# The affine step of both token norms: eight ScalarE activations in place of three VectorE operations

### What is the reference?

```python
def _ln_t(v, eps=1e-05):
    m = jnp.mean(v, axis=-1, keepdims=True)
    s = jnp.var(v, axis=-1, keepdims=True)
    return (v - m) / jnp.sqrt(s + eps)
...
x = x + _L0_conv_ref(_gn(x), ...)
t = _to_tokens(x)
t = t + _L1_attn_ref(_ln_t(t))
t = t + _L1_ffn_ref(_ln_t(t), ...)
```

### What was edited?

VectorE no longer subtracts the mean from the tokens nor multiplies them by the reciprocal root. It forms the per-token bias, minus mean times reciprocal root, and ScalarE writes the normalised tokens with one activation for each of the eight token slots, with that bias and the reciprocal root as scale per partition. For `v1` the activation reads the 64 channels twice and writes 128 columns. TensorE waits for each slot by itself before its transpose, where it waited for halves. The logarithm, the exponential and the three small products on 128x8 stay. The list of semaphores and the allocation of `ln_nb` in place of `ln_x` are left out of the diff.

```diff
-            def layer_norm(i):
+            def layer_norm(i, src, dst, name, copies):       # ScalarE
                 act.wait_ge(s["ln_var"], i + 1)
                 act.activation(ln_l[:], ln_v[:], ACT.Ln).then_inc(s["ln_act"], 1)
                 act.wait_ge(s["ln_act"], 2 * i + 1)
                 act.activation(ln_r[:], ln_l[:], ACT.Exp, scale=-0.5).then_inc(s["ln_act"], 1)
+                act.wait_ge(s["ln_ready"], i + 1)
+                for j in range(J):
+                    act.activation(dst[:, j, :].rearrange("p (r c) -> p r c", r=copies),
+                                   src[:, j:j + 1, :].to_broadcast([P, copies, C]), ACT.Identity,
+                                   bias=ln_nb[:, j:j + 1], scale=ln_t[:, 2, j:j + 1]).then_inc(s[name], 1)
...
             def keys(b):                                     # TensorE; router_rows(b) alike with n3
                 for j in range(J):
-                    if j % (J // 2) == 0:
-                        pe.wait_ge(s["v1_ready"], 2 * b + j // (J // 2) + 1)
-                        pe.sem_inc(s["pe_seen"], 1)
+                    pe.wait_ge(s["v1_ready"], J * b + j + 1)
+                    pe.sem_inc(s["pe_seen"], 1)
                     last = pe.transpose(pB[:, j * P:j * P + P], v1[:, j, :], ident[:])
...
-            def layer_norm(i, src, dst, name, copies):
+            def layer_norm(i, src):                          # VectorE
...
                 dve.tensor_scalar(ln_v[:], ln_mv[:, :, 1], EPS, None, ALU.add).then_inc(s["ln_var"], 1)
-                on("ln_vec", base + 3)(dve.tensor_tensor(ln_x[:], src, bc(ln_mv[:, :, 0], C), ALU.subtract))
                 dve.wait_ge(s["ln_act"], 2 * i + 2)
...
-                for js in (slice(0, J // 2), slice(J // 2, J)):
-                    dve.tensor_tensor(dst[:, js, :].rearrange("p j (r c) -> p j r c", r=copies),
-                                      ln_x[:, js, :].unsqueeze(2).to_broadcast([P, J // 2, copies, C]),
-                                      ln_t[:, 2, js].unsqueeze(2).unsqueeze(3).to_broadcast([P, J // 2, copies, C]),
-                                      ALU.mult).then_inc(s[name], 1)
+                dve.scalar_tensor_tensor(ln_nb[:], ln_mv[:, :, 0], -1.0, ln_t[:, 2, :],
+                                         ALU.mult, ALU.mult).then_inc(s["ln_ready"], 1)
...
             def gates(b):                                    # VectorE
                 base = GATE_VEC * b
                 dve.wait_ge(s["lg_made"], b + 1)
+                dve.wait_ge(s["n3_ready"], J * b + J)
```

More of the change, by code:

```diff
@@ L135, in hybrid_block @@
         ln_t = sb("ln_t", [P, 3, J])
-        ln_x = sb("ln_x", [P, J, C])
+        ln_nb = sb("ln_nb", [P, J])
         v1 = sb("v1", [P, J, 2 * C])
@@ L171, in hybrid_block @@
             pos_ready scan_vec sum_vec s_made q_ready scanned y_ready yc_made sq_ready
-            var_made rstd_ready yz_ready proj_made pT_ready proj_turned x2_vec ln_vec ln_var ln_act v1_ready t1_made
+            var_made rstd_ready yz_ready proj_made pT_ready proj_turned x2_vec ln_vec ln_ready ln_var ln_act v1_ready t1_made
             keys_high keys_low
@@ L180, in hybrid_block @@
         block = ctx.enter_context(nc.Block())
-        SCAN_VEC, LN_VEC, GATE_VEC = 20, 6, 17
+        SCAN_VEC, LN_VEC, GATE_VEC = 20, 5, 17
         LIVE_VEC = 18
@@ L450, in _ @@
             softplus_log(1)
-            layer_norm(0)
+            layer_norm(0, x2, v1, "v1_ready", 2)
             front(3)
@@ L461, in step @@
                 attended(b)
-                layer_norm(2 * b + 1)
+                layer_norm(2 * b + 1, x3, n3, "n3_ready", 1)
                 router_inputs(b)
@@ L477, in step @@
                     softplus_log(b + 2)
-                layer_norm(2 * b + 2)
+                layer_norm(2 * b + 2, x2, v1, "v1_ready", 2)
                 experts(b, 0)
@@ L487, in _ @@
             attended(B - 1)
-            layer_norm(2 * B - 1)
+            layer_norm(2 * B - 1, x3, n3, "n3_ready", 1)
             router_inputs(B - 1)
@@ L687, in router_rows @@
                 for j in range(J):
-                    if j % (J // 2) == 0:
-                        pe.wait_ge(s["n3_ready"], 2 * b + j // (J // 2) + 1)
-                        pe.sem_inc(s["pe_seen"], 1)
+                    pe.wait_ge(s["n3_ready"], J * b + j + 1)
+                    pe.sem_inc(s["pe_seen"], 1)
                     last = pe.transpose(pD[0:C, j * P:j * P + P], n3[:, j, :], ident[:])
@@ L1027, in norm1 @@
                     pA[:, HALF:L].rearrange("p (i h c) -> p h i c", h=2, c=C), ALU.add))
-                layer_norm(2 * b, x2[:], v1[:], "v1_ready", 2)
+                layer_norm(2 * b, x2[:])
             def live_state(b, n, xab):
@@ L1061, in layer_norm @@
                 dve.tensor_scalar(ln_v[:], ln_mv[:, :, 1], EPS, None, ALU.add).then_inc(s["ln_var"], 1)
-                on("ln_vec", base + 3)(dve.tensor_tensor(ln_x[:], src, bc(ln_mv[:, :, 0], C), ALU.subtract))
                 dve.wait_ge(s["ln_act"], 2 * i + 2)
-                on("ln_vec", base + 4)(dve.tensor_tensor(ln_t[:, 0, :], ln_r[:], ln_v[:], ALU.mult))
-                on("ln_vec", base + 5)(dve.scalar_tensor_tensor(ln_t[:, 1, :], ln_t[:, 0, :], -0.5, ln_r[:],
+                on("ln_vec", base + 3)(dve.tensor_tensor(ln_t[:, 0, :], ln_r[:], ln_v[:], ALU.mult))
+                on("ln_vec", base + 4)(dve.scalar_tensor_tensor(ln_t[:, 1, :], ln_t[:, 0, :], -0.5, ln_r[:],
                                                                 ALU.mult, ALU.mult))
-                on("ln_vec", base + 6)(dve.scalar_tensor_tensor(ln_t[:, 2, :], ln_t[:, 1, :], 1.5, ln_r[:],
+                on("ln_vec", base + 5)(dve.scalar_tensor_tensor(ln_t[:, 2, :], ln_t[:, 1, :], 1.5, ln_r[:],
                                                                 ALU.add, ALU.mult))
-                for js in (slice(0, J // 2), slice(J // 2, J)):
-                    dve.tensor_tensor(dst[:, js, :].rearrange("p j (r c) -> p j r c", r=copies),
-                                      ln_x[:, js, :].unsqueeze(2).to_broadcast([P, J // 2, copies, C]),
-                                      ln_t[:, 2, js].unsqueeze(2).unsqueeze(3).to_broadcast([P, J // 2, copies, C]),
-                                      ALU.mult).then_inc(s[name], 1)
+                dve.scalar_tensor_tensor(ln_nb[:], ln_mv[:, :, 0], -1.0, ln_t[:, 2, :],
+                                         ALU.mult, ALU.mult).then_inc(s["ln_ready"], 1)
             def keys(b):
@@ L1093, in attended @@
                 on("x3_vec", 4 * b + 4)(dve.tensor_tensor(x3[:], x2[:], x3[:], ALU.add))
-                layer_norm(2 * b + 1, x3[:], n3, "n3_ready", 1)
+                layer_norm(2 * b + 1, x3[:])
             def gates(b):
```

### Where does the old version spend its time?

The page is one execution under the profiler, slowest core; times in us unless marked ns, Lnnn a source line. Parts: engine busy times, 40 slices in busy tenths (PEclk is TensorE's granted clock), DMA queues, the critical chain, the costliest instruction groups (busy, mean ns, idle before and its releaser), DMA issues.

```text
span 356.8 us, 3568 instructions
## 1 busy us (share of the span) xinstructions
PE 276.8 (78%) x1039; PEld 122.3 (34%) x1039; DVE 259.4 (73%) x514; ACT 153.4 (43%) x302; POOL 16.9 (5%) x18
## 2 busy tenths in 40 slices
PE   3889990079869959978997798789949949794675
PEld 2534340024223223525332235353213515321553
DVE  7635999915487997499999947999999297604380
ACT  1548903015586500575734016667420244662142
POOL 6000300000200000030000000300000000000000
PEclk9699997559989978989999699899997978998568
DMA  6100000000000000000000000000000000000000
GB/s 179 22 0 3 0 0 1 0 0 0 0 3 0 0 2 1 0 0 1 29 1 0 0 0 0 0 2 29 0 2 0 0 1 0 31 0 1 0 0 31
DMA packets 4343, 3.02 MB, mean 8 GB/s; under 512 B 2276, under 2 KB 3432, under 8 KB 4328
## 3 DMA queue, kind: packets, MB, share of 16 engines
q1 hardware_dynamic: 4328, 2.84, 2.8%
HBM read 1.79 MB, written 1.05 MB: 8 GB/s over the span
## 4 chain that ended last, share of the span: by engine, by line
DVE 43%; PE 38%; issue 10%; ACT 7%; DVEq 1%; POOL 0%; POOLq 0%; ACTq 0%
PE pA L618 10%; DVE xpad L1132 4%; PE pA L501 3%; PE pC L548 3%; PE pB L501 3%; PE pC L674 3%; PE pD L709 3%; PE pC L699 3%; DVE hs L988 2%; DVE hs L989 2%; DVE hs L978 2%; DVE bu L964 2%; PE pC L733 2%; DVE hs L979 2%; PE pD L664 1%
## 5 line engine op out<-in xcount | busy, mean ns | idle before, releaser
L399 ACT ACTIVATE probs<-pD 128x512 f32<-128x512 f32 x64 | 37.6, 593 | 30.9 <-PE pD L665 30.6
L618 PE MATMUL pA<-hs,center 128*128 128x512 f32 x48 | 37.1, 944 | 11.3 <-DVEq L1007 11.3
L674 PE MATMUL pC<-probs,v 128*64 128x512 f32 x128 | 34.5, 616 | 1.4 <-ACT probs L399 1.0
L664 PE MATMUL pD<-keys_hl 128*128 128x512 f16 x64 | 24.9, 389 | 2.9 <-DVE keys_hl L1080 2.6
L1132 DVE TENSOR_TENSOR xpad<-xpad,gate 128x512 f32<-128x512 f32 x32 | 24.6, 820 | 2.8 <-PE pD L709 2.3
L709 PE MATMUL pD<-ident,xpad 128*128 128x128 f32 x128 | 21.4, 314 | 4.9 <-ACT sp_pos L333 1.9
L665 PE MATMUL pD<-keys_lh,keys_hl 128*128 128x512 f16 x64 | 24.4, 382 | 0.0
L422 ACT ACTIVATE probs<-pD 128x512 f32<-128x512 f32 x32 | 18.1, 595 | 12.7 <-PE pD L709 12.7
L618 PEld LDWEIGHTS pA<-hs,center 128*128 128x128 f32 x48 | 12.1, 260 | 31.9 <-issue 19.9
L383 ACT ACTIVATE ln_l<-ln_v 128x8 f32<-128x8 f32 x8 | 1.7, 209 | 49.3 <-DVE ln_v L1061 49.3
L548 PE MATMUL pC<-xpad,wconv_pair 128*128 128x512 f32 x48 | 22.4, 616 | 0.1
(11 more groups left out here) (207 smaller groups left out, 535.8 us busy)
## 6 DMA issues: line engine op xcount, KB each, us to landing
x_tok<-in_x_dram SPq DMA_DIRECT2D x4, 256.0 KB, 3.6
out_dram<-x SPq DMA_DIRECT2D x3, 256.0 KB, 2.0
out_dram<-x SPq DMA_DIRECT2D x2, 128.0 KB, 2.5
cw_pair<-in_L_conv_conv_w_dram SPq DMA_DIRECT2D x2, 96.0 KB
cw_last<-in_L_conv_conv_w_dram SPq DMA_DIRECT2D x1, 192.0 KB
w_in<-in_L_conv_w_in_dram SPq DMA_DIRECT2D x2, 64.0 KB
expert<-in_L_ffn_expert_w_dram SPq DMA_DIRECT2D x2, 64.0 KB
bias_blk<-in_L_ffn_expert_b_dram SPq DMA_DIRECT2D x8, 2.0 KB
```

Source lines behind the costliest of these rows:

```text
L399: act.activation(probs[:, m, half(hh)], pD[:, half(u % 2)], ACT.Exp, scale=KEY_SCALE ** -2, accum_out=o_s[:, m, hh:hh + 1]).then_inc(s["pr ...
L618: pe.matmul(pA[:, half(hh)], center[:], views[k][:, hh * H // 2:(hh + 1) * H // 2, :], start=k == 0, stop=False)
L664: pe.matmul(bank, own, keys_hl[:, half(hh)], start=True, stop=False)
L674: last = pe.matmul(pC[hh * C:hh * C + C, 0:HALF], v1[:, m, 0:C], probs[:, m, half(hh)], start=m == 0, stop=m == J - 1)
```

### What were the times without the change?

| | |
|---|---|
| time, median of 3 runs | 358.62 us (357.95 to 358.7) |
| the profiled execution | 358.47 us, span 356.8 us |
| granted TensorE clock, mean | 0.877 |
| PE busy | 276.8 us (78%) |
| DVE busy | 259.4 us (73%) |
| ACT busy | 153.4 us (43%) |
| chain that ended last, by engine | DVE 43%, PE 38%, issue 10%, ACT 7% |

### Faster or slower?

Change in run time: +3.6%.

| | before | after |
|---|---|---|
| time, median of 4 runs | 358.28 us (355.7 to 358.7) | 371.7 us (368.15 to 373.91) |
| ratio after to before, 95% interval | | 1.0357 (1.0255 to 1.0459) |
| PE busy | 276.8 us | 290.4 us |
| DVE busy | 259.4 us | 248.1 us |
| ACT busy | 153.4 us | 176.8 us |

The forecast was 362.3 us, with 359.0 to 365.0 as its range: the direction is right, the size is not.

The account below looks back on a forecast made before the run. The prediction took the chain of waits around `norm1` to run through VectorE, with the keys' low parts then waiting for ScalarE. Losses of 2 x 0.9 + 1.0 + 1.0 + 0.1 = 3.9 us gave 362.3 us, range 359.0 to 365.0.

Parts of the forecast that it names:

- The step that failed: ScalarE's activations at each norm: 0.22 us apiece on 128 columns, partly overlapped, 1.75 us for eight.
- The gain on VectorE: Around `norm1`, VectorE free about 1.2 us sooner, but not kept, because the keys' low parts wait for ScalarE.
- The first image: Silu work and keys stand behind the activations on ScalarE: 1.0 us lost.
- The two images in the loop and the last one: Keys' copies queue behind activations on ScalarE: 0.9 us lost twice in the loop, about 1.0 us in the last image.
- the 0.75 us put down: On ScalarE, the two experts' copies between activations and first keys' copy, from 170.5 to 171.25 us.
- The norm into n3: TensorE waits for its products only in the last image, where waiting for slots instead of halves about balances: 0.1 us.
- The sum: Whole kernel: 2 x 0.9 + 1.0 + 1.0 + 0.1 = 3.9 us lost, forecast 362.3 us.

Follow-up runs that it names:

- the change in its second execution: The changed kernel run again with no edit, for a second profile, against the kernel before: 369.77 us against 357.13 us, ratio 1.0376 (1.0318 to 1.0435).

### Why the prediction had the direction right and the size wrong

**The main cause.** The affine step became eight ScalarE activations, each with two operands per partition, ahead of everything else that ScalarE owed the chain. One such activation takes 478 ns on 128 columns and the next follows 0.39 us later, so eight take 3.19 us. With the operands replaced by a number and all else left in place, eight took 1.71 us, and the kernel 361.75 us in place of 369.77 us, against 357.13 us for the kernel before. So 8.0 of the 12.6 us come with the operands: 0.09 us an operand, 16 of them a norm, 1.5 us at each norm into `v1`. In the profiles 7.0 of these 8.0 us lie at the norms themselves. A lower TensorE clock over the whole run is not needed for a loss: with one of the two operands kept, the kernel took 364.94 us against 355.41 us at nearly the same granted clock (0.887 to 0.888 against 0.882 to 0.899).

**The step that failed.** The prediction put an activation on 128 columns at 0.22 us, by taking the 0.21 us of 8 columns and the 0.38 us of 256, going between them and allowing for overlap, and so eight at 1.75 us. Measured were 0.39 us and 3.19 us. Those two rows were activations without an operand per partition. The price of the other kind stood in the same trace of the kernel before, in the group normalisation, which also has bias and scale per partition; the second line is an exponential of equal width with neither, and the third an exponential with a scale per partition alone (nanoseconds: shortest, median, longest):

```profile
L304 ACT ACTIVATE xpad<-probs,gbias,grstd x4: 1243/1245/1247, 12.6 to 37.9; 64x1024 f32<-64x1024 f32 x4
...
L335 ACT ACTIVATE sp_exp<-sp_abs x4: 1053/1056/1057, 32.5 to 221.7; 128x1024 f32<-128x1024 f32 x4
...
L348 ACT ACTIVATE decay<-delta,a_neg x4: 1137/1148/1149, 39.2 to 244.6; 128x1024 f32<-128x1024 f32 x4
```

The difference between the first two, 189 ns, is that of the two operands: 478 against 294 ns is 184 ns on 128 columns. The last two have the same function, and one operand makes 92 ns, so the price does not come from the function. The Trainium skill has the same rule, in "ScalarE: Activation LUTs", section "What ACT_TABLE_LOAD costs": 186 ns + 0.833 ns a column with immediate scale and bias, 93 ns more for each operand that is a pointer, and 93 ns of overlap back to back. The traces agree: by that rule 293, 386 and 479 ns on 128 columns, measured 294, 387 and 478 ns.

**The gain on VectorE is lost: right.** The forecast said that VectorE is free sooner but then waits for the keys' copies. It does: 3.11 us idle at the first low part in the second image, where it had hardly waited before.

**The first image: much too low.** The forecast put 1.0 us for it without working it out; the stretch from the norm to the last low part of the keys grew by 4.4 us. Before, ScalarE started the table load for the Silu work 0.02 us after the norm's exponential, without waiting for VectorE (start us, us):

```profile
96.89 0.21 ACT L385 ACTIVATE ln_r<-ln_l 128x8 f32<-128x8 f32 x1
97.12 1.28 ACT L323 ACT_TABLE_LOAD   x1
```

In the changed kernel it first waits 0.84 us for VectorE's small products, then runs the activations for 3.19 us, and TensorE's transposes wait for the Silu work behind them:

```profile
93.96 0.21 ACT L385 ACTIVATE ln_r<-ln_l 128x8 f32<-128x8 f32 x1
95.01 3.19 ACT L388 ACTIVATE v<-x,ln_nb,ln_t 128x128 f32<-128x128 f32 x8 [0.84 <-DVE ln_nb L1071]
98.21 1.28 ACT L323 ACT_TABLE_LOAD   x1
```

The forecast left out the wait for the small products, and its 1.0 us is less than its own 1.75 us for eight activations, which all stand ahead of the table load here. Even without the operands this stretch grew by 2.9 us.

**The two images in the loop and the last one: too low for the price, too high for the rest.** Forecast 0.9 us a loop image and 1.0 us for the last; measured 1.7 and 2.1 us. Without the operands it was 0.2 and 0.6 us, since the experts' copies took 0.53 us up to the keys' copy in place of the 0.75 us put down, and activations started a little earlier.

**The norm into n3: wrong for the last image.** Right was that TensorE waits for it only once; in the other three images the way to the logits is the same within 0.2 us. But the last image was said to balance at 0.1 us. With this norm alone changed the kernel took 359.68 us, against 357.13 us: 2.55 us lost. Of the profiles' difference 1.0 us lies between the end of attention and the logits, as eight activations took 2.76 us and the router's copies stand behind them; without the operands that stretch was as long as before (9.99 against 10.06 us). Another 2.2 us lie behind the logits, which the forecast did not look at.

**The sum.** Without the operands the measured loss is 4.6 us, near the forecast 3.9 us, but that is luck, by errors that offset each other: too little for the first image, too much for the loop. With them, the stretches at the norms account for 9.8 + 1.0 = 10.8 of 12.6 us. The forecast's addition is 0.2 us off, which changes nothing here: 358.62 us, the time before at hand then, and 3.9 us make 362.5 us.

**What stays open.** The other 1.8 us are not tied to one step by a run. In the profiles the largest difference beside those at the norms lies at the end of the last image, from the logits to the last output sums on VectorE. In order: the kernel before, the change in its second execution, the change for the norm into `n3` alone, and the change with TensorE's waits for four slots at once put back (columns: stretch, us, busy time of PE, PEld, DVE, ACT and POOL, then the granted clock as a share of full speed, DMA share, GB/s):

```profile
336.94:352.53 15.59, 10.94 (x69) 7.32 (x69) 9.07 (x28) 5.71 (x12) 0.00 (x0) 0.76 0.00 0
345.71:363.45 17.74, 13.39 (x69) 8.74 (x69) 9.16 (x28) 5.92 (x12) 0.00 (x0) 0.64 0.00 0
335.77:353.55 17.78, 13.42 (x69) 8.77 (x69) 9.17 (x29) 5.92 (x12) 0.00 (x0) 0.63 0.00 0
350.76:366.36 15.60, 10.95 (x69) 7.31 (x69) 9.08 (x29) 5.71 (x12) 0.00 (x0) 0.76 0.01 1
```

The stretch is 2.2 us longer at a lower granted clock (in the first execution of the change 18.22 us at 0.61), and with the waits for four slots it is as before. So the single slots at `n3` may cost something here, but these are single profiles; with those waits the ratio of the whole was 1.0441 (1.0353 to 1.0529), against 1.0376 (1.0318 to 1.0435) for the whole change, so a gain is not shown in the time. Other stretches of TensorE work at a lower clock vary from one execution to another.

### What carries over to other kernels?

Price a small ScalarE activation by its operands too: in this kernel each bias or scale per partition added 93 ns to instructions of 240 to 294 ns, so an affine step cut into eight was dearer (3.19 us) than the subtraction and two broadcast products on VectorE that it replaced (0.68 + 1.29 us). Look for a row with the same kinds of operands in the trace before interpolating by size. And before work moves to the engine that is less busy, list what that engine still owes the chain behind it, and what it must now wait for ahead of it: here ScalarE was busy 43% of the span before and yet stood in front of the chain at every norm into `v1`.

### What did the hardware show unexpectedly?

The operand's price is the same 93 ns for 64 and 128 columns, and it stays with activations that follow each other back to back: eight took 1.71, 2.45 and 3.19 us with none, one and two.

In the changed kernel the four matmuls for the scan's inputs took 3.49 us in the second image, against 1.88 us before. The granted clock falls to about half just there (columns: stretch, us, busy time of PE, PEld, DVE, ACT and POOL, then the granted clock as a share of full speed, DMA share, GB/s):

```profile
173.60:176.60 3.00, 2.39 (x9) 1.14 (x10) 0.49 (x1) 3.00 (x10) 0.00 (x0) 1.00 0.00 0
177.10:180.60 3.50, 3.50 (x7) 1.17 (x6) 3.27 (x6) 1.84 (x4) 0.00 (x0) 0.52 0.00 0
```

During the transposes, between which TensorE waits for activations, 2.4 GHz is granted; in the matmuls behind them about 1.2 GHz (0.52). With waits for halves it was 0.52 too; with one operand or none the same matmuls took 1.88 us. But the spacing of the transposes does not decide it: in the third image they were spaced alike (2.99 us for eight) and the matmuls behind them took 1.88 us, and with one operand, where the eight transposes took 2.34 us, it was the third image in which they took 3.45 us. What lowers the clock here stays open. The way from the last low part to the state sums was 0.7 us longer in that image (25.55 against 24.83 us), so it costs, but little.

Executions differ by some 3 us before the first norm. The addition that opens the first norm began at 93.8 us in the profile before and at 91.6 us with only the norm into `n3` changed; between 60 and 90 us the granted clock was 0.64 in one and 0.74 in the other. A difference of that size between two single profiles is therefore no evidence of a change behind it.
